# Column sums of W1: one full-width pass against two narrow steps in TensorE's column groups

### What does this kernel compute?

```python
# block 1: attention-like scan
h = x_norm(x)                        # layernorm, then rmsnorm with gamma
q, kv, a = split(einsum('bnd,ed->bne', h, w_qkva), 3)
a = sigmoid(a)
y = associative_scan(a * y_prev + kv)    # along the sequence
x = x + q * y
# block 2: 8 experts, all computed, mixed by a softmax gate
u = layernorm(x)
gate = softmax(u @ Wg + bg)                             # 8 experts
h = relu(einsum('bsd,edh->bseh', u, W1) + b1)           # H = 128
y = einsum('bseh,eho->bseo', h, W2) + b2
x = x + einsum('bse,bseo->bso', gate, y)
```

### Which lines change?

The first step (`w1_parts`, at (5, 0)) makes, for both halves, 8 matmuls with only 32 columns of weights. Block k goes to column group k % 4, so that each 32-row part of the bank holds the sums of two blocks. ScalarE copies the bank to bf16 (high part), VectorE subtracts that from the bank (low part); both lie in `xn`, which is idle then. The second step (`w1_sums`, at (6, 0) and (6, 1)) adds the four parts with two matmuls per half against `fold`, a 128x128 matrix that holds 1 where row and column agree modulo 32. The three VectorE operations behind it are as before. `fold` is made by two small VectorE operations ahead of phase A of chunk 0.

```diff
--- before.py
+++ after.py
@@ -117,6 +117,7 @@
         sele = sb("sele", [128, 32], BF16)
         selw = sb("selw", [128, 128], BF16)
         ones = sb("ones", [128, 128], BF16)
+        fold = sb("fold", [128, 4, 32], BF16)
         ident = sb("ident", [128, 128], F32)
         identb = sb("identb", [128, 128], BF16)
         gam = sb("gam", [128, KC], F32)
@@ -575,16 +576,42 @@
             st["psT"] = t
             return t
 
+
+        fs = s8[:].rearrange("p a b -> p (a b)")
+        t = DVE.do(lambda e: e.tensor_reduce(fs, ident[:].rearrange("p (r m) -> p m r", m=32), AX.X, ALU.add), id_t)
+        fold_t = DVE.do(lambda e: e.tensor_copy(fold[:], fs.unsqueeze(1).broadcast_to([128, 4, 32])), t)
+
         w1b_tok = [None, None]
 
+        w1p = [[xn[:, 2 * h, 0:TC], xn[:, 2 * h + 1, 0:TC]] for h in range(2)]
+        w1part = [None, None]
+
+        def w1_parts():
+
+
+            banks = [ring_take() for _ in range(2)]
+            for h in range(2):
+                b = banks[h]
+                for k in range(KC):
+                    g = k % 4
+                    t = PE.do(lambda e, k=k, g=g, h=h, b=b: e.matmul(
+                        ps[b][32 * g:32 * g + 32, :], selw[:, 0:32], w1[:, 4 * h:4 * h + 4, k, :], start=(k < 4),
+                        stop=(k >= 4)),
+                        w1_t[h], ms["selw"], ring_free[b] if k == 0 else None, tick=(k == KC - 1))
+                hi = ACT.do(lambda e, h=h, b=b: e.activation(w1p[h][0], ps[b][:], AF.Copy), t, *xn_free)
+                w1part[h] = DVE.do(lambda e, h=h, b=b: e.tensor_tensor(w1p[h][1], ps[b][:], w1p[h][0], ALU.subtract),
+                                   hi)
+                ring_free[b] = w1part[h]
+
         def w1_sums(h):
 
 
             b = ring_take()
-            for k in range(KC):
-                t = PE.do(lambda e, k=k: e.matmul(ps[b][:], selw[:], w1[:, 4 * h:4 * h + 4, k, :], start=(k == 0),
-                                                  stop=(k == KC - 1)),
-                          w1_t[h], ms["selw"], ring_free[b] if k == 0 else None, tick=(k == KC - 1))
+            for k in range(2):
+                t = PE.do(lambda e, k=k: e.matmul(ps[b][:], fold[:].rearrange("p r m -> p (r m)"), w1p[h][k],
+                                                  start=(k == 0), stop=(k == 1)),
+                          w1part[h], fold_t, ring_free[b] if k == 0 else None, tick=(k == 1))
+            xn_free[2 * h], xn_free[2 * h + 1] = t, t
             sl = slice(h * 512, (h + 1) * 512)
             t = DVE.do(lambda e: e.tensor_tensor(b1f[:, sl], ps[b][:], b1f[:, sl], ALU.add), t, b1_t)
             ring_free[b] = t
@@ -787,8 +814,9 @@
         hk = {}
         ln2_hooks(hk, 0, A_PLACES)
         stat_hooks(hk, 1)
-        add(hk, (5, 0), lambda: w1_sums(0))
-        add(hk, (6, 0), lambda: w1_sums(1))
+        add(hk, (5, 0), w1_parts)
+        add(hk, (6, 0), lambda: w1_sums(0))
+        add(hk, (6, 1), lambda: w1_sums(1))
         bn_hooks(hk, 2)
         phase_a(1, hk)
 
```

### What does the profiler show before the change?

How to read it: one execution, slowest core, us unless ns; L and a number is a source line. 1 busy time by engine, 2 the same in 40 slices (tenths; PEclk the granted TensorE clock), 3 DMA queues, 4 the chain that set the end, 5 groups by cost and what they waited for, 6 DMA issues and landing times.

```text
span 332.4 us, 4912 instructions; the slowest of 8 cores (330.7 to 332.4 us)
## 1 busy us (share of the span) xinstructions
PE 315.9 (95%) x1570; PEld 144.0 (43%) x1601; DVE 185.1 (56%) x411; ACT 96.1 (29%) x150; POOL 59.2 (18%) x120
## 2 busy tenths in 40 slices
PE   7579999699999999999999999999999999999996
PEld 3235454354444444444444444444444444444442
DVE  0835386542778785463578774453678346643433
ACT  2471314464225421301426322203325530200000
POOL 3780003311131123000222123001131310000000
PEclk9999999979999999999999999999999999999999
DMA  6999999999940300877830200977000300155033
GB/s 147 227 165 172 228 225 183 238 183 216 199 141 0 126 4 0 119 192 260 174 145 0 98 33 1 163 195 246 32 0 1 129 0 0 51 122 211 1 121 132
DMA packets 18953, 40.53 MB, mean 122 GB/s; under 512 B 10128, under 2 KB 10416, under 8 KB 17904
## 3 DMA queue, kind: packets, MB, share of 16 engines
q1 hardware_dynamic: 15632, 25.47, 27.9%
q0 software_dynamic: 3296, 14.75, 23.3%
HBM read 40.25 MB, written 8.42 MB: 146 GB/s over the span
## 4 chain that ended last, share of the span: by engine, by line
PE 81%; DVE 7%; issue 5%; DMA 2%; ACT 2%; POOL 2%; DVEq 0%; POOLq 0%; SPq 0%; ACTq 0%
PE ps L614 42%; PE ps L683 17%; PE ps L701 16%; DVE bst L266 2%; DMA xtok<-xt 2%; PE ps L676 2%; PE ps L407 1%; DVE sc L627 1%; ACT xn L300 1%; PE ps L585 1%; PE ps L312 1%; PE ps L433 1%; PE ps L421 1%; PE ps L642 1%; DVE bb L254 0%
## 5 line engine op out<-in xcount | busy, mean ns | idle before, releaser
L614 PE MATMUL ps<-pb,wq 128*128 128x512 bf16 x750 | 169.8, 381 | 2.1 <-issue 0.6
L614 PEld LDWEIGHTS ps<-pb,wq 128*128 128x128 bf16 x768 | 74.8, 98 | 89.0 <-issue 5.4
L650 POOL TENSOR_TENSOR xb<-xb,sc 128x512 f32<-128x512 f32 x24 | 30.5, 1269 | 159.2 <-DVE sc L636 119.6
L683 PE MATMUL ps<-pb,w 128*128 128x512 bf16 x251 | 56.7, 379 | 0.3
L701 PE MATMUL ps<-h1g,w 128*128 128x512 bf16 x249 | 56.3, 379 | 0.5 <-issue 0.2
L621 ACT ACTIVATE asig<-ps 128x512 f32<-128x512 f32 x32 | 19.0, 595 | 110.2 <-PE ps L614 97.7
L627 DVE TENSOR_TENSOR_SCAN sc<-asig,carry,ps 128x512 f32<-128x512 f32 x24 | 30.7, 1279 | 33.3 <-ACT sqr L395 18.3
L704 DVE TENSOR_TENSOR xb<-ps,xb 128x512 f32<-128x512 f32 x32 | 22.1, 692 | 31.4 <-PE ps L701 31.4
L701 PEld LDWEIGHTS ps<-h1g,w 128*128 128x128 bf16 x256 | 24.4, 98 | 29.9 <-issue 1.8
L683 PEld LDWEIGHTS ps<-pb,w 128*128 128x128 bf16 x256 | 24.3, 98 | 30.1 <-issue 2.2
L686 DVE SCALAR_TENSOR_TENSOR h1g<-ps,grep 128x512 bf16<-128x512 f32 x32 | 22.1, 692 | 26.0 <-PE ps L683 25.9
(11 more groups left out here) (107 smaller groups left out, 172.1 us busy)
## 6 DMA issues: line engine op xcount, KB each, us to landing
xtok<-xt SPq DMA_DIRECT2D x12, 512.0 KB, 11.4
outd<-xb SPq DMA_DIRECT2D x12, 512.0 KB, 4.2
wq<-wqd POOLq DMA_DIRECT2D x7, 768.0 KB, 23.3
grep<-gscr SPq DMA_DIRECT2D x4, 1024.0 KB, 5.7
xb<-xd SPq DMA_DIRECT2D x8, 512.0 KB, 6.0
w<-xt POOLq DMA_DIRECT2D x4, 512.0 KB, 29.3
xb<-xd POOLq DMA_DIRECT2D x4, 512.0 KB, 46.5
w<-w1d POOLq DMA_DIRECT2D x2, 1024.0 KB, 51.4
```

The lines of the kernel that those rows point to most:

```text
L614: mm[i] = PE.do(lambda e, k=k: e.matmul(ps[banks[i]][:], wq[:, j, i, k, :], hbc[:, k, :], start=(k == 0), stop=(k == KC - 1)), h[k] if j = ...
L650: x2 = POOL.do(lambda e: e.tensor_tensor(xc[:, j, :], xc[:, j, :], sc[s][:], ALU.add), at, x_t[c][j])
L683: t = PE.do(lambda e, k=k: e.matmul(ps[b][:], w1[:, e_, k, :], xbf_of[c][:, k, :], start=False, stop=(k == KC - 1)), C[c]["xbf"][k] if e_ ...
```

### How long did it take before?

| | before |
|---|---|
| median of 3 runs | 334.42 us |
| profiled execution, its own time | 333.93 us |
| its span (slowest core) | 332.4 us |
| spans of the 8 cores | 330.7 to 332.4 us |
| granted TensorE clock, mean of a core | 0.995 to 1.0 |
| TensorE (PE) busy | 315.9 us, 95% |
| VectorE (DVE) busy | 185.1 us, 56% |
| ScalarE (ACT) busy | 96.1 us, 29% |
| GpSimd (POOL) busy | 59.2 us, 18% |

### What was predicted before the run?

TensorE was taken to bound the kernel around the W1 sums: 3.47 - 0.92 - 0.87 = 1.68 us saved, less at most some tenths of waiting, net 1.4 to 1.7 us. Forecast 332.9 us, range 332.0 to 334.3 us.

### Faster or slower?

Run time stayed within half a per cent, down by 0.48%.

The changed kernel takes 333.05 us (median of 12 runs, 332.5 to 334.54) against 334.64 us for the kernel before in the same jobs (12 runs, 334.27 to 336.11). The ratio is 0.9952, 95% interval 0.9938 to 0.9966, or 1.1 to 2.1 us faster. The forecast was 332.9 us.

A forecast was written before the change was run, and what follows sets the result against it.

The forecast's parts named there:

- The concurrency: First step of the W1 sums: four 32-column matmuls run at once in 0.23 us, so four sets take 0.92 us.
- The second step, predicted 0.87 us: Merging the parts of the W1 sums on TensorE: four full matmuls, 0.87 us.
- The sum on TensorE: TensorE time at the W1 sums: old series 3.47 us, less 0.92 and 0.87 us, so 1.68 us saved.
- the saving reaches the end: TensorE's saving at the W1 sums shortens the kernel, less some tenths of waiting before the first expert matmuls.
- moving VectorE's operations costs little: Group 6 gets both halves' operations, 2.1 us each; VectorE about 2 us late, TensorE waiting at most some tenths.
- the strongest case against the forecast: VectorE delays group 6's scan and product past projections needing their banks; TensorE waits about 2 us, kernel takes 334.7 us.

### Why was the prediction right?

**The main cause.** The kernel became faster because the sums of W1 hold TensorE for 1.84 us instead of 3.47 us, on a stretch where hardly anything else waits. Four 32-column matmuls in different column groups run at once: the 16 of the first step took 0.98 us together. With the same 16 put one after another in a single column group they took 3.55 us, and the kernel took 336.40 us, 0.6% longer than the kernel before at 334.62 us. Narrowness alone gains nothing.

**The concurrency, predicted from rows of another place: right.** The prediction took 0.23 us for four matmuls from the statistics matmuls of the same shape, and so 0.92 us for the first step; it took 0.98 us. The Trainium skill (TensorE: Matmul & The Clock Gate, Measured speedup vs the span model) gives 2.38 times for three column tiles of 32 with 512 columns. No run here has three; four groups against one are 3.55 / 0.98 = 3.6 times here, over whole series of 16.

**The second step, predicted 0.87 us: right.** It took 0.43 us per half, 0.86 us.

**The sum on TensorE, predicted 1.68 us saved: 1.63 us measured.** The first step took 0.06 us more than forecast. It lies at its end, where the projection that follows needs full-width weights again and its loads begin after 0.42 us of idle. The same change of weights no longer stands ahead of the sums, where 0.08 us came back on seven of eight cores (0.87 to 0.79 us from the first statistics matmul to the first W1 matmul; the same stretch is 0.79 to 0.82 us with the narrow matmuls in one column group and 0.86 or 0.87 us with full-width sums that are cut short). The sum had neither. The Trainium skill (TensorEngine Tiling (Array Packing), Key Properties) says that changing the tiling mode drains TensorE. The traces agree in kind: each change between 128 and 32 rows of weights that one experiment added cost 0.1 us.

**That the saving reaches the end, less some tenths at one wait: right, and closer to its limit than the prediction said.** The stretch between the first W1 matmul and the first use of their result fell from 17.81 to 16.59 us on every core, 1.22 us. The wait was where it was forecast, 0.32 us for the scan of group 7, and with the lost overlap it cost 0.39 us. With one pair of batch statistics moved behind that scan the stretch was 16.2 us and the wait was gone there, but 0.43 us came back at the next opening of banks. VectorE is nearly the second limit of this stretch: with 12 of the 16 old matmuls left out, 2.60 us less of TensorE, the stretch fell by 1.80 us and the time by 1.6 us only, because TensorE then waited 0.63 us for a bank that VectorE was still reading.

**That moving VectorE's operations costs little: right.** The full old sums at the new places took 334.69 us against 334.87 us, ratio 0.9999. So the move alone is no part of the gain. VectorE was forecast about 2 us late in group 6. Its product there began 121.48 - 116.66 = 4.82 us ahead of the first use of `w1b` before, and 122.42 - 0.39 - 118.78 = 3.25 us ahead after, with the wait taken off: 1.6 us late against TensorE. No projection waited for it, and the strongest case against the forecast, a TensorE wait of 2 us behind VectorE, shrank to 0.3 us.

**What the prediction did not have.** 1.22 us is less than the measured 1.6 us (1.1 to 2.1). Another 0.3 us came back in phase A of the third chunk: from the first use of the sums to the end the mean of the eight cores is 210.9 us before and 210.6 us after. There one scan had begun 0.35 us late before, and no longer did after. It isn't the W1 sums: the kernel before with one more tile and four unused small VectorE operations near its start lost the late scan too, with its W1 stretch unchanged. So 1.22 us in the stretch, 0.08 us just ahead of it and 0.3 us behind it make the 1.6 us. The prediction expected 1.4 to 1.7 us from the W1 sums alone, and they gave 1.3 us, because the wait cost 0.39 us. That the total was met so closely is partly luck: a fifth of the gain came from a side effect that was not forecast, and it made up for most of the wait.

### What carries over to other kernels?

A constant matrix that spreads a sum over all 128 output rows can be split: sum into four 32-column groups at once, then merge with one more matmul. That paid here because 8 summands became 2 turns plus 2 merging matmuls; with fewer summands less is left. An estimate by these prices, for four summands a half: the full-width series would take 8 x 0.217 = 1.74 us, the first step 0.98 us less two sets of 0.23 us, the second 0.86 us, which saves 0.36 us. With two summands a half the second step alone would take as long as the old sums (4 x 0.217 = 0.87 us). Price a tiled series from rows of the same shape and grouping elsewhere in the kernel, and never from its width alone.

Before counting a TensorE saving as time, look at how much later the engine behind it (here VectorE, which frees the banks) could run: here 2.60 us removed gave 1.80 us, and 1.63 us gave 1.22 us. What counts is the place: what was taken out ahead of a bank that VectorE still held was kept only in part, what was taken out behind it in full. For differences below 1%, compare the stretch between two fixed matmuls on each core, not the span.

### What did the runs show of the hardware?

- Four matmuls of 128 rows and 32 columns, in four column groups, ran at once: 16 took 0.98 us. In one column group 16 took 3.55 us, as long as 16 with 128 columns (3.47 us) or a little longer.
- The stretch from the first W1 matmul was the same within 0.01 us on all eight cores of a kernel. Counted from the statistics matmuls it was the same within 0.03 us, with one exception (17.48 against 17.39 us). Spans of the same execution differed by up to 4 us.
- Each change of TensorE between full weights and weights of 32 rows cost about 0.1 us, four of them 0.40 us.
- A scan of VectorE began 0.35 us later in the three kernels without the added tile and the four small added VectorE operations than in the four with them (5.53 or 5.54 us against 5.18 or 5.19 us behind the scan ahead of it). In one of these the added operations stand some 150 us ahead of the scan and nothing uses them. Each kernel was profiled once. Whether the tile, the number of instructions or their place in the code does it was not tried and stays open.
